# Other step numbers for the end-of-batch work of an attention layer, and a plain product in a Newton step

## What was changed

In newton3 the second operation becomes a tensor_tensor product in place of a scalar_tensor_tensor with the scalar 1.0. In ENDS, for all batch elements but the last, the statistics, variance, root, scale, normalisations and sum move two steps earlier, and sw moves from step 31 to step 45. The steps at which other functions run, and the order within a step, stay as they were. In GpSimd's order the sum of step 49 comes ahead of the own_band and corr of step 50, where that of step 51 came behind them.

```diff
@@ -220,7 +220,7 @@
     dv.step(stt(dv, y, tmp, -0.5, tmp, ALU.mult, ALU.mult))
     dv.settle()
-    dv.step(stt(dv, y, y, 1.0, v, ALU.mult, ALU.mult))
+    dv.step(tt(dv, y, y, v, ALU.mult))
     dv.settle()
     return stt(dv, y, y, 1.5, tmp, ALU.add, ALU.mult)
 
@@ -441,8 +441,8 @@
-        ENDS = [{"heads": 17, "ct": 19, "mo": 29, "sw": 31, "stats": (34, 36, 38, 40), "var": 42, "root": 42, "scale": 46,
-                 "norm": (47, 48, 49, 50), "sum": 51, "last": (58, 58, 60, 60), "lastvar": 62}] * NB
+        ENDS = [{"heads": 17, "ct": 19, "mo": 29, "stats": (32, 34, 36, 38), "var": 40, "root": 40, "scale": 44, "norm": (45, 46, 47, 48),
+                 "sw": 45, "sum": 49, "last": (58, 58, 60, 60), "lastvar": 62}] * NB
         ENDS += [{"heads": 14, "ct": 16, "mo": 18, "stats": (19, 19, 19, 19), "var": 19, "root": 19, "scale": 20, "norm": (20, 20, 20, 20),
                   "sw": 19, "sum": 21, "last": (22, 22, 22, 22), "lastvar": 22}]
```

## The program it belongs to

```python
xn = _layernorm(x, axis=-1)
x = x + _L0_attn_ref(xn, ...) + _L0_ffn_ref(xn, L0_ffn_weight)

def _L0_ffn_ref(x, weight):
    b_weight = jnp.sign(weight)
    return jnp.einsum('bsi,oi->bso', x, b_weight)
```

## Where the time went without the edit

| | |
|---|---|
| time, median of 3 runs | 2131.05 us (2128.51 to 2132.76) |
| the profiled execution | 2132.76 us, span 2130.9 us, mean granted clock 0.965 |
| TensorE busy | 1912.8 us, 90% of the span |
| VectorE busy | 1676.0 us, 79% |
| ScalarE busy | 1465.8 us, 69% |
| GpSimd busy | 1214.1 us, 57% |

### Profiler output for the unedited kernel

How to read it: one execution, slowest core, us unless ns; L and a number is a source line. 1 busy time by engine, 2 the same in 40 slices (tenths; PEclk the granted TensorE clock), 3 DMA queues, 4 the chain that set the end, 5 groups by cost and what they waited for, 6 DMA issues and landing times.

```text
span 2130.9 us, 38803 instructions
## 1 busy us (share of the span) xinstructions
PE 1912.8 (90%) x13494; PEld 1456.2 (68%) x13494; DVE 1676.0 (79%) x3903; ACT 1465.8 (69%) x2914; POOL 1214.1 (57%) x1026
## 2 busy tenths in 40 slices
PE   4899999999999999587986999999999878899998
PEld 3666666666666666464674788888887656668797
DVE  7788989888888898458187888888888787764686
ACT  5777878787878777343324767777777777776675
POOL 3878878787878786147162455555555454437300
PEclk7999999999999999679998999999999989999999
DMA  6998888888888886200100000000001000002000
GB/s 185 324 304 298 292 299 293 303 287 298 292 298 301 293 299 235 90 0 1 39 1 6 1 1 1 1 1 1 1 1 31 1 1 1 1 15 91 25 2 40
DMA packets 72264, 263.99 MB, mean 124 GB/s; under 512 B 10822, under 2 KB 30406, under 8 KB 71558
## 3 DMA queue, kind: packets, MB, share of 16 engines
q1 hardware_dynamic: 71126, 256.53, 35.6%
q10 hardware_dynamic: 944, 4.98, 0.6%
HBM read 140.17 MB, written 121.31 MB: 123 GB/s over the span
## 4 chain that ended last, share of the span: by engine, by line
PE 41%; ACT 7%; DVE 6%; POOL 1%; issue 1%; DVEq 0%; ACTq 0%; POOLq 0%
PE PS L157 11%; PE PS L335 8%; PE PS L161 8%; PE PS L163 7%; PE PS L162 7%; ACT AR L167 3%; ACT L167 1%; DVE DR L181 1%; DVE AR L185 1%; ACT PT L171 1%; DVE PT L181 1%; POOL AR L176 1%; DVE AR L193 1%; ACT AR L171 1%; POOL X L181 0%
## 5 line engine op out<-in xcount | busy, mean ns | idle before, releaser
L167 ACT ACTIVATE AR<-PS,AR 128x512 f32<-128x512 f32 x1024 | 697.8, 689 | 244.7 <-DVE AR L193 142.0
L193 DVE TENSOR_REDUCE AR<-PS 128x1 f32<-128x512 f32 x896 | 615.3, 687 | 92.2 <-PE PS L163 76.8
L335 PE MATMUL PS<-ident,AR 128*128 128x128 f32 x3816 | 584.3, 277 | 54.8 <-ACT AR L171 19.6
L335 PEld LDWEIGHTS PS<-ident,AR 128*128 128x128 f32 x3816 | 432.7, 142 | 168.4 <-issue 56.3
L157 PE MATMUL PS<-AR 128*128 128x128 bf16 (+7 forms) x4126 | 483.0, 359 | 69.6 <-DVE AR L181 20.3
L181 POOL TENSOR_TENSOR AR<-AR 128x512 f32<-128x512 f32 (+6 forms) x325 | 389.6, 1214 | 219.2 <-DVE AR L181 101.1
L157 PEld LDWEIGHTS PS<-AR 128*128 128x128 bf16 (+4 forms) x4126 | 275.9, 131 | 274.4 <-DVE AR L181 117.1
L176 POOL TENSOR_SCALAR AR<-AR 128x512 f32<-128x512 f32 (+1 forms) x146 | 251.7, 1724 | 274.9 <-DVE AR L1743 205.0
L171 ACT ACTIVATE AR<-PS 128x512 f32<-128x512 f32 (+3 forms) x596 | 346.6, 586 | 81.5 <-PE PS L335 46.8
L171 ACT ACTIVATE PT<-PS 128x512 fp32r<-128x512 f32 x320 | 191.3, 598 | 167.0 <-PE PS L335 133.1
L181 DVE TENSOR_TENSOR PS<-PS,AR 128x192 f32<-128x192 f32 (+1 forms) x512 | 201.5, 394 | 96.7 <-PE PS L580 93.5
(11 more groups left out here) (175 smaller groups left out, 2938.1 us busy)
## 6 DMA issues: line engine op xcount, KB each, us to landing
scr<-AR SPq DMA_DIRECT2D x128, 800.0 KB, 4.3
XN<-scr SPq DMA_DIRECT2D x85, 768.0 KB, 6.4
AR<-scr SPq DMA_DIRECT2D x43, 768.0 KB, 6.3
AR<-qsc SPq DMA_DIRECT2D x96, 192.0 KB
qsc<-AR SPq DMA_DIRECT2D x16, 384.0 KB, 4.7
qsc<-AR SPq DMA_DIRECT2D x16, 256.0 KB, 4.7
AR<-in_wgu SPq DMA_DIRECT2D x16, 256.0 KB, 3.1
qsc<-AR SPq DMA_DIRECT2D x16, 128.0 KB, 4.6
```

Of the source, the lines that this page charges most:

```text
L167: return ac.e.activation(out, in_, func, bias=bias, scale=scale, accum_out=accum)
L193: return dv.e.tensor_reduce(out, in_, AX.X, ALU.max, negate=True)
L335: return pe.e.transpose(out, in_, ident[0:k, 0:k])
```

## Forecast, written ahead of the run

In layer 0, TensorE and VectorE were taken as both nearly full, so a TensorE wait is lost time. Seven batch ends, 0.9 us lost against 1.3 gained each, sum to -2.8 us: 2128.5 us, range 2119 to 2137.

## Timing with the edit

Slower: a run takes 0.60% more time than it did.

The changed kernel takes 2143.15 us (median of 4, 2142.15 to 2145.38) against 2130.21 us before (median of 4, 2128.51 to 2132.76): 12.9 us slower, ratio 1.0060 with a 95% interval of 1.0045 to 1.0076. The prediction had 2128.5 us and a range up to 2137.

What follows compares the result with a forecast made beforehand.

Steps and rivals of the forecast that it cites:

- the Newton step's new product: newton3 at seven batch ends: the new product handles four elements per row there, so it was worth nothing.
- The late tail: GpSimd's three operations moved ahead of step 50's band and correction: VectorE stalls some 1.5 us, 0.9 us lost per end.
- The gain from moving the sign-weight product: sw moved from step 31 to 45: TensorE's 0.74 us wait goes, part of its work hidden; 1.3 us per batch end.
- The second only moves: Transposes' wait for sw's eviction, 4.8 us in seven times, was to stay but move to the transposes of step 47.
- The strongest way to the slower side: Batch ends: none of TensorE's moved work hidden, GpSimd's lateness passed on in full; +5.3 us, so 2136.

## Review

### Why the prediction was wrong

**The main cause was not in its sum.** The prediction called the Newton step's new product worth nothing, because it handles four elements per row, and gave the move of the whole Newton step from step 46 to 44 no term at all. That move is the largest cost in the 12.9 us by which the kernel got slower. At step 46 of the kernel before, GpSimd runs nothing beside the Newton step in four of seven batch ends, and in the three others it is finishing an operation; at step 44 GpSimd, which runs ahead of VectorE, has just begun to cut a head's band, 2.37 us long. VectorE's four small operations, 0.74 us alone, then wait for GpSimd's running operation: one of them takes 1.74 us, the four take 2.6 us together, and each of seven batch ends pays 2.0 to 2.5 us at that step (2.12 in the mean). When only GpSimd's band was moved behind a correction, with VectorE's list unchanged, the operations took 0.75 us again and the kernel 2134.1 us, where a kernel with the wait, on the same chip, took 2145.3; at the one batch end where the band could not be moved, the 1.74 us stayed.

The Trainium skill states the rule under which this falls: on its page "SBUF — State Buffer", section "Summary: rules for kernel authors", a VectorE instruction with two SBUF inputs and a GpSimd operation that reads SBUF exclude each other, and the second to issue is fully blocked until the first has finished. The trace agrees: VectorE's product ends at 331.26 us and GpSimd's band at 331.23, while VectorE's additions with one input in PSUM take their usual 0.36 us (128x192) beside a running GpSimd, as the one at 342.01 us does while the next band runs from 341.91.

**The operation's kind was judged rightly, for what it costs by itself.** With scalar_tensor_tensor put back at the new place the kernel was 12.9 us slower than before, as with the plain product.

**The late tail was read rightly and sized a little low.** The prediction had GpSimd's three last operations of a batch end push the band and the correction behind VectorE's need, 1.5 us of VectorE and 0.9 us of time per batch end. VectorE waited 1.30 us in the batch end shown, and steps 53 to 57 grew by 1.11 us in the mean, by 1.43 in the kernel with the band moved. With the tail's order left as it was before the change, and all else changed, the kernel took 2136.6 us against 2132.4 before, where the full change is 12.9 us slower.

**The gain from moving the sign-weight product was read rightly where it arises; its net size hangs on what stands at the new place.** The prediction had 1.3 us per batch end, the move of its eviction included. Steps 32 to 34 shrank by 1.35 us. With this product alone moved and the Newton step left at 46, steps 46 to 48 gave back 1.05 us: net 0.55 us per end, 2.9 us in the time. With the whole change but GpSimd's band moved and its tail in the old order, steps 46 to 48 gave back 0.11 us, as the Newton step had left them, and the six batch ends without the wait gained 1.23 us each in the mean. So 1.3 was close for the changed kernel, but the room that the Newton step's move makes was not in the prediction's reasoning. "The second only moves" was inexact: TensorE's transposes waited 4.8 us in seven times before, 6.9 after, and 10.3 with the product alone moved.

**A second effect came with the first.** In three of the seven batch ends of the profiled execution TensorE's granted clock fell to 0.50 for some 3.4 us, in one of them from 438.4 to 441.9 us, at the end of a stretch in which TensorE had waited 1.25 and 0.98 us, and a step there is 1.3 us longer than in the other ends; the kernel before kept 1.00 there. No run separates this from the wait. But such drops stand at batch ends only in the three traces in which all seven ends have the wait (3, 2 and 1 of them), and in none of the five others; the kernel with the band moved has the wait at one end and no drop.

The account per batch end: -1.35 (steps 32 to 34, the product moved away), -0.20 (steps 35 to 44), +2.12 (the Newton step behind GpSimd), +0.53 (steps 46 to 48, clock drops included), -0.13 (steps 49 to 52), +1.11 (the late tail), in all +2.07, seven times 14.5 us in the traces; the medians differ by 12.9. With the band moved and the tail's order as before, and the rest of the change kept, the kernel took 2125.0 us against 2130.8.

The strongest way to the slower side named by the prediction, 2136 us, had the tail and the unhidden work in it. The time went past it because the wait that decided was in neither.

### What to carry to other kernels

Before a small VectorE operation on SBUF is moved, look in the timeline at what GpSimd runs at the new place: the price is not the operation's own 0.16 us but what is left of GpSimd's running one, here up to 1.75 us in all, and where VectorE and TensorE were both nearly full it was paid in full (2.12 us per batch end at that step). Such a wait showed as a long duration of a tiny instruction, not as idle time, so it is missing from the views of waits; compare the mean of a tiny shape with its shortest. Moving GpSimd's operations can be the better cure: with its band and tail moved the kernel was 5.8 us faster than before the change, with VectorE's Newton step and what follows it moved back 4.3 us.

### What the runs showed of the hardware

The sign was in the trace before the change. In the kernel before, a tensor_scalar of four elements, which has one tensor input, took 1.02 us in one batch end, 0.88 in another and 0.17 in the five others, and it too ended with GpSimd's operation:

```profile
221.94 1.05 POOL L181 TENSOR_TENSOR AR<-AR,XN 128x512 f32<-128x512 f32 x1
...
221.99 1.02 DVE L176 TENSOR_SCALAR AR<-AR 128x4 f32<-128x4 f32 x1
```

In the same trace the first operation of the Newton step took 0.57, 0.30 and 0.48 us in three ends and 0.15 in four. So on this chip tensor_tensor, scalar_tensor_tensor and tensor_scalar on SBUF all waited (1.75, 1.74 and 1.08 us at most over the traces). In the eight traces every four-element operation of these kinds in layer 0 that took more than 0.2 us, 58 of them, ended within 0.03 us of the end of a GpSimd operation. In batch elements 1 to 7 the steps outside the batch ends repeated within 0.03 us from one kernel to the next, but for one step that differed by 0.12 in four of the traces, so a difference of 0.2 us at one step can be read from single traces; the first batch element repeated less well, with single steps 1 us apart where the granted clock differed.
